# Dense stage of a graph-network kernel: the edge terms computed in two column groups, and the load of x issued behind another store

## The chip, the cores and the metric

The kernel runs on one core of one Trainium2 chip. The metric is device time in microseconds (us) of one execution. The engines of a core work beside each other and wait for one another through semaphores: TensorE (PE in the rows; PEld is its weight load), VectorE (DVE), ScalarE (ACT), GpSimd (POOL), and SyncE, whose queue (SPq) issues most DMAs.

## The reference

The reference takes 50000 nodes with 256 features each, 12500 edges sorted by destination, and features per edge. It chains two layers, each followed by a residual sum and a layer norm:

```python
edge_index = jnp.stack([src, dst])
x = _layernorm(x + _L0_gnn_ref(edge_index, x, ln_w, ln_b, W1, att_src1, att_dst1, b1, W2, att_src2, att_dst2, b2))
x = _layernorm(x + _L1_gnn_ref(x, edge_index, edge_attr_256, W1, b1, W2, b2, gamma, beta))
```

`_L0_gnn_ref` is a layer norm and two graph attentions (8 heads of 64, then 1 head of 256) with an ELU between them. Every node has a loop to itself beside the given edges. The score of an edge and a head is leaky_relu(a_src[source] + a_dst[destination]), with a_src and a_dst linear in the normed features of a node; scores pass a softmax over the edges with one destination, and the shares weigh the sum of the sources' rows. `_L1_gnn_ref` adds relu(x[src] + edge_attr) per destination to x, runs a two-layer MLP, adds the residual and norms. All is float32.

## The kernel before, in words

Only a quarter of the 50000 nodes can be the end of an edge. So the kernel first computes, in its **dense stage** (`dense`, line 984), the result of every node as if it had no edge but its own loop; later stages (`gat1_softmax`, `gat1_messages`, `gat2_...`, `gine`) redo the nodes that edges reach and overwrite their rows.

**Tiling of the dense stage.** The nodes are cut into 98 groups of up to 512 (four per partition). Each engine walks over steps; in step c it does a fixed list of stages, each for group c minus a lag, and the order of that list is written out by hand in one `each_group(...)` call per engine. Steps are a hardware loop of four steps per turn with the ends unrolled. Two engines never share a program: they meet through semaphores alone.

A group passes: load of x (SP, L1093, tile `dense_x`); sums for the norm (`x_sums` on DVE, L1419); normed x (`norm_x` on ACT); its transposes (`turn_x` on PE, L1143, reading `dense_xn`); a split of the transposed x into a high and a low part for fp32r products (`xt_hi` on ACT, `xt_lo` on DVE, L1455); the first weight (`gat1(0)` to `gat1(3)`, L1164 to L1166); ELU in parts on ACT, DVE and POOL (`elu_lo_of`, L1381, is a subtraction on POOL); the second weight (`gat2`, L1194 to L1201, reading `elu_hi` and `elu_lo`); the row `dense_y` (`make_y`, L1489), its norm, the transposes of the normed row (`turn_x1`), their split (`zt_hi`, and `zt_lo` on DVE, L1465), the MLP (`mlp_hidden`, `mlp_out`), the row `dense_v` (`make_v`, L1509), its gain (`gain`, L1519), and the last norm and store.

`turn_x` and `turn_x1` write the same two banks of PSUM. That is why `turn_x` of group c waits (`after(pe, zt_lo_set, item, -3)`) until DVE has read group c-3 out of these banks by its two `zt_lo` (L1465). These two instructions stand on DVE behind `x_sums`, `v_sums`, `ends_sums_of`, `gain` and others, in this order:

```python
(6, make_v(0)), (0, x_sums), (6, v_sums), (1, ends_sums_of), (2, elu_of(0)), (1, ends_variance), (7, shift_of("s")),
(6, gain), (4, lo_of_x1(0)), (5, lo_of_hidden(0)), (1, ends_shift_of), (2, elu_of(3)), (0, shift_of("x")), (5, lo_of_x1(1))
```

(`lo_of_x1(1)` stands first in the list of the next step.)

**The edges in the dense stage.** Group c also carries tile c of 128 edges. POOL gathers the rows of x of the 128 sources and of the 128 destinations (`edge_ends`); they are normed, turned by four PE transposes (`turn_ends`, L1236), copied to `ends_t` by ACT (`copy_ends`), and stored (`store_turned`, L1114, `ht_dram`). `terms_of_ends` (L1243) multiplies them by the 16 attention columns `a1n` (8 heads, source and destination): one product of 16 columns by 256 moving columns (128 sources, then 128 destinations) per half of the features, in plain fp32. ACT copies the 16x256 result to `edge_terms` (L1348) and SP stores it (L1120, `terms_dram`). `mlp_hidden(0)` reuses the bank afterwards. `gat1_softmax` loads all terms at its start (L663) and adds them on DVE (L634).

**SP's queue.** SP is in order; each DMA instruction waits for its semaphore before it is issued. `load` of group c waits until `dense_y` of group c-4 is made, since `dense_x` has four buffers. `store_terms` waits for ACT's copy, `store_out` for the last norm, `store_h2` (`dense_h`) for ACT's copy, `store_x1` for the norm of y.

**DVE and `dense_v`.** `make_v` of a group waits until the store of group c-2's `dense_v` (two buffers) has landed.

Of the kernel before, what the change touches and what calls it, by code (L numbers as in the profile page):

```python
# [36 lines left out]
P = 128  # L37
# [96 lines left out]
def build(nc, x, src, dst, edge_attr, ln_w, ln_b, g_w1, att_src1, att_dst1, g_b1, g_w2, att_src2,  # L134
# [14 lines left out]
    with ctx:  # L149
# [8 lines left out]
        k.ends_dram = nc.dram_tensor("ends_dram", [T, P, 2 * P], F32).ap()  # L158
        k.terms_dram = nc.dram_tensor("terms_dram", [T, 2 * H, 2 * P], F32).ap()
        k.fix_dram = nc.dram_tensor("fix_dram", [T, P, D], F32).ap()  # L160
# [16 lines left out]
        k.ones = sb("ones", [P, P], F32R)  # L177
        k.a1n = sb("a1n", [P, KC, 2 * H])
        k.fix_bias = sb("fix_bias", [P, D + 2], F32R)
# [58 lines left out]
def prepare(nc, k, src, dst, ln_w, ln_b, g_w1, att_src1, att_dst1, g_b1, g_w2, att_src2, att_dst2,  # L238
# [5 lines left out]
    with ctx:  # L244
# [99 lines left out]
        @block.gpsimd  # L344
        def _(pool):
            nc.gpsimd.memset(rows[:, 0, :], 0)
            nc.gpsimd.memset(rows[:, 1, :], NO_NODE)
            nc.gpsimd.memset(rows[:, 2, :], 2 * NO_NODE)
            nc.gpsimd.memset(rows[:, 3, :], NO_NODE).then_inc(tab_set[0], 1)
            nc.gpsimd.memset(k.ident[:, :], 0.0).then_inc(ident_set[0], 1)  # L350
            pool.wait_ge(ident_set[0], 1)
            nc.gpsimd.affine_select(out=k.ident[:, :], in_=k.ident[:, :], compare_op=ALU.not_equal,
                                    fill=1.0, base=0, pattern=[[-1, P]], channel_multiplier=1)\
                .then_inc(ident_set[0], 1)
            nc.gpsimd.memset(k.half[:, :], -0.5)
            nc.gpsimd.memset(k.eps[:, :], LN_EPS)
            nc.gpsimd.memset(k.minus_one[:, :], -1.0)
            nc.gpsimd.memset(ones_f[:, :], 1.0)
            nc.gpsimd.memset(k.ones[:, :].bitcast(F32), 1.0)
            nc.gpsimd.memset(k.fix_bias[:, :].bitcast(F32), 0.0)  # L360
            nc.gpsimd.memset(k.row_bias[:, :, :, :].bitcast(F32), 0.0).then_inc(ones_set[0], 1)
            nc.gpsimd.memset(k.prev_col[:, :], -1.0).then_inc(prev_set[0], 1)

        @block.vector
        def _(dve):
# [83 lines left out]
            is_end = k.ident[:, P - 1:P]  # L449
            link(v.tensor_tensor(a1_rest[:, :], a1_const[:, :], k.a1n[:, KC - 1, :], ALU.subtract))  # L450
            link(v.scalar_tensor_tensor(k.a1n[:, KC - 1, :], a1_rest[:, :], is_end, k.a1n[:, KC - 1, :], ALU.mult, ALU.add))

# [156 lines left out]
def gat1_softmax(nc, k):  # L609
# [4 lines left out]
    with ctx:  # L614
        link_sem, terms_in = sem("link"), sem("terms_in")
        shifted, exps_set, shares_set, shares_turned, tables_set = (
            sem("shifted"), sem("exps_set"), sem("shares_set"), sem("shares_turned"), sem("tables_set"))
        terms = sb("terms", [T, 2 * H, 2, P])
        scores = sb("scores", [T, 2, H, P])
# [9 lines left out]
        def _(dve):  # L629
            link = Link(dve, link_sem)  # L630

            dve.wait_ge(terms_in[0], 16)
            for j in range(2):
                last = dve.tensor_tensor(scores[:, j, :, :], terms[:, 0:H, j, :], terms[:, H:2 * H, 1, :], ALU.add)  # L634
            link(last)
# [25 lines left out]
        @block.sync  # L661
        def _(sp):
            sp.dma_start(terms[:, :, :, :].rearrange("t n j e -> t (n j e)"),  # L663
                         k.terms_dram[:, :, :].rearrange("t n e -> t (n e)")).then_inc(terms_in[0], 16)
            sp.wait_ge(terms_in[0], 16)

# [317 lines left out]
def dense(nc, k, x, out):  # L984
# [13 lines left out]
    with ctx:  # L998
# [38 lines left out]
        ends_t = ring("ends_t", 2, [P, 2, KC, P])  # L1037
        edge_terms = ring("edge_terms", 2, [2 * H, 2, P])
        ends_sums, ends_ve, ends_rstd, ends_shift = (
# [49 lines left out]
        def _(sp):  # L1089
# [28 lines left out]
            def store_terms(item, p):  # L1118
                sp.wait_ge(terms_set.at(item), terms_set.count(item))
                sp.dma_start(k.terms_dram[bass.ds(item.index(), 1), :, :].rearrange("t n e -> (t n) e"),  # L1120
                             edge_terms[item.slot(2)][:, :, :].rearrange("n j e -> n (j e)"))\
                    .then_inc(terms_out.at(item), 16)

            each_group(sp, (0, load), (4, store_x1), (1, store_own), (1, store_turned), (1, store_terms),
                           (7, store_out), (3, store_h2))
            for back in range(4):
# [10 lines left out]
        def _(pe):  # L1137
# [102 lines left out]
            def terms_of_ends(item, p):  # L1240
                pe.wait_ge(ends_copied.at(item), ends_copied.count(item))
                for c in range(KC):
                    last = pe.matmul(hid_bank[0][0:2 * H, 0:2 * P], k.a1n[:, c, :], ends_t[item.slot(2)][:, :, c, :],  # L1243
                                     start=(c == 0), stop=(c == KC - 1))
                last.then_inc(terms_ps.at(item), 1)
# [6 lines left out]
        def _(act):  # L1252
# [91 lines left out]
            def copy_terms(item, p):  # L1344
                act.wait_ge(terms_ps.at(item), terms_ps.count(item))
                if item.follows(2):
                    act.wait_ge(terms_out.at(item - 2), terms_out.count(item - 2, 16))
                act.activation(edge_terms[item.slot(2)][:, :, :].rearrange("n j e -> n (j e)"),  # L1348
                               hid_bank[0][0:2 * H, 0:2 * P], ACT.Copy).then_inc(terms_set.at(item), 1)

# [803 lines left out]
```

## Time and profile before

| | |
|---|---|
| median of 3 runs | 3695.89 us (3695.43 to 3709.24) |
| the profiled execution | 3676.64 us, of which the span from first to last instruction is 3674.9 us |
| PE busy | 3117.1 us (85%) |
| DVE busy | 2900.6 us (79%) |
| ACT busy | 2246.3 us (61%) |
| POOL busy | 2408.6 us (66%) |
| granted TensorE clock, mean over the span | 0.946 of full speed |

The page also cuts the span into 40 slices of 92 us and gives each engine's busy share in tenths, and TensorE's granted clock in tenths of full speed:

```profile
PE   0899999999999999999999994499999801667986
DVE  3588888888888888888888886788888655876887
...
PEclk8899999999999999999999997699999955998999
```

The first slice is preparation; slices 1 to 23 (up to about 2270 us) are the dense stage, in which PE and its clock stand at 9, that is 90% or more; the rest are the stages for nodes with edges.

### The profile page before, as it was taken

How to read it: one execution, taken by the hardware profiler on the slowest of the kernel's cores; microseconds unless marked ns; L12 is line 12 of the kernel's file. 1: busy time of each engine (PE TensorE's matmuls, PEld its weight loads, DVE VectorE, ACT ScalarE, POOL GpSimd, SP SyncE). 2: the span in 40 equal slices, each digit the busy share in tenths (PEclk: the TensorE clock that was granted, in tenths of full speed). 3: DMA queues.
4: the chain of work that ended last, by engine and by line, in shares of the span. 5: the costliest groups of instructions: out<-in, count | busy, mean ns of one | idle time of the engine just before them, and what ended most of it. 6: DMA issues, size and time to landing. Idle time of an engine off the chain costs nothing. (4 is left out here: it accounts for less than half of the span.)

```text
span 3674.9 us, 67244 instructions
## 1 busy us (share of the span) xinstructions
PE 3117.1 (85%) x18439; PEld 2629.3 (72%) x18439; DVE 2900.6 (79%) x5977; ACT 2246.3 (61%) x4514; POOL 2408.6 (66%) x2429
## 2 busy tenths in 40 slices
PE   0899999999999999999999994499999801667986
PEld 0688888888888888888888884388888700336775
DVE  3588888888888888888888886788888655876887
ACT  0677777777777777777777773255555400664554
POOL 0577776767767677767777772266666573776886
PEclk8899999999999999999999997699999955998999
DMA  2333333333333333333433332134443332764443
GB/s 56 105 121 125 129 133 127 121 123 131 131 128 121 124 132 130 128 121 124 138 130 121 124 125 75 51 115 117 119 122 119 101 96 78 222 208 136 147 151 99
DMA packets 280905, 450.15 MB, mean 122 GB/s; under 512 B 34568, under 2 KB 195899, under 8 KB 280712
## 3 DMA queue, kind: packets, MB, share of 16 engines
q1 hardware_dynamic: 247882, 366.78, 29.8%
q0 software_dynamic: 32928, 82.38, 7.4%
q14 instruction: 68, 0.56, 0.0%
q8 instruction: 27, 0.44, 0.0%
HBM read 198.58 MB, written 258.02 MB: 124 GB/s over the span
## 5 line engine op out<-in xcount | busy, mean ns | idle before, releaser
L1381 POOL TENSOR_TENSOR dense_elu_lo<-dense_elu,dense_elu_hi 128x512 fp32r<-128x512 f32 x392 | 528.6, 1356 | 262.0 <-ACT dense_elu_hi L1314 261.5
L1200 PE MATMUL bank<-w_part,dense_elu_hi 128*128 128x256 f32 x1568 | 441.9, 282 | 0.0
L1201 PE MATMUL bank<-w_part,dense_elu_lo 128*128 128x256 f32 x1568 | 439.9, 281 | 0.0
L1199 PE MATMUL bank<-w_part,dense_elu_hi 128*128 128x256 f32 x1568 | 439.5, 280 | 0.0
L1371 POOL TENSOR_TENSOR dense_ve_rstd_shift<-dense_ve_rstd_shift,minus_half 128x4 f32<-128x4 f32 x392 | 399.3, 1019 | 32.7
L1164 PE MATMUL bank<-dense_xt_hi,w1n_part 128*128 128x512 f32 x784 | 320.6, 409 | 5.4 <-DVE dense_xt_lo L1455 5.0
L1166 PE MATMUL bank<-dense_xt_hi,w1n_part 128*128 128x512 f32 x784 | 312.1, 398 | 0.0
L1165 PE MATMUL bank<-dense_xt_lo,w1n_part 128*128 128x512 f32 x784 | 311.2, 397 | 0.0
L1314 ACT ACTIVATE dense_elu_hi<-dense_elu 128x512 fp32r<-128x512 f32 x392 | 244.4, 624 | 95.7 <-DVE dense_elu L1475 95.7
L1200 PEld LDWEIGHTS bank<-w_part,dense_elu_hi 128*128 128x128 f32 x1568 | 294.7, 188 | 8.8
L1201 PEld LDWEIGHTS bank<-w_part,dense_elu_lo 128*128 128x128 f32 x1568 | 296.5, 189 | 0.0
L1199 PEld LDWEIGHTS bank<-w_part,dense_elu_hi 128*128 128x128 f32 x1568 | 295.3, 188 | 0.0
L1475 DVE SCALAR_TENSOR_TENSOR dense_elu<-dense_elu,bank 128x512 f32<-128x512 f32 x392 | 265.0, 676 | 36.1 <-ACT dense_elu L1303 34.9
L1303 ACT ACTIVATE dense_elu<-bank,minus_one 128x512 f32<-128x512 f32 x392 | 254.3, 673 | 14.0 <-PE bank L1166 11.5
L1419 DVE BATCH_NORM_STATS2 dense_sums<-dense_v 128x6 f32<-128x512 f32 x392 | 257.5, 699 | 0.3
L1332 ACT ACTIVATE dense_edge_ends<-dense_edge_ends,dense_ends_shift,dense_ends_rstd 128x256 f32<-128x256 f32 x196 | 107.4, 595 | 215.2 <-DVE dense_ends_shift L1548 214.3
L1200 PE MATMUL bank<-mw_part,dense_hid_hi 128*128 128x256 f32 x784 | 222.4, 284 | 0.0
L1199 PE MATMUL bank<-mw_part,dense_hid_hi 128*128 128x256 f32 x784 | 222.3, 284 | 0.0
L1201 PE MATMUL bank<-mw_part,dense_hid_lo 128*128 128x256 f32 x784 | 221.3, 282 | 0.0
L1455 DVE TENSOR_TENSOR dense_xt_lo<-bank,dense_xt_hi 128x512 fp32r<-128x512 f32 x196 | 133.7, 682 | 110.8 <-ACT dense_xt_hi L1267 110.8
L1368 POOL TENSOR_SCALAR dense_ve_rstd_shift<-dense_sums 128x4 f32<-128x4 f32 x392 | 79.3, 202 | 215.0 <-DVE dense_sums L1419 197.8
L908 POOL TENSOR_TENSOR gat_messages_msg_lo<-gat_messages_msg,gat_messages_msg_hi 128x512 fp32r<-128x512 f32 x98 | 130.9, 1336 | 130.2 <-ACT gat_messages_msg_hi L853 130.1
(325 smaller groups left out, 10606.8 us busy)
## 6 DMA issues: line engine op xcount, KB each, us to landing
dense_x<-in_x SPq DMA_DIRECT2D x97, 512.0 KB
h_dram<-dense_h SPq DMA_DIRECT2D x97, 512.0 KB, 4.2
x_dram<-dense_y SPq DMA_DIRECT2D x97, 512.0 KB, 3.3
out<-dense_v SPq DMA_DIRECT2D x97, 512.0 KB, 2.7
ht_dram<-dense_ends_t SPq DMA_DIRECT2D x98, 256.0 KB, 2.0
gat_messages_ht<-ht_dram SPq DMA_DIRECT2D x98, 256.0 KB
x_own_dram<-dense_edge_ends SPq DMA_DIRECT2D x98, 128.0 KB, 2.8
ends_dram<-gat_messages_ends SPq DMA_DIRECT2D x98, 128.0 KB, 1.7
```

Of the source, the lines that this page charges most:

```text
L1164: pe.matmul(to, w[0][:, c, ch], chunk(hi[:, c, :, :]), start=(c == 0), stop=False)
L1165: pe.matmul(to, w[0][:, c, ch], chunk(lo[:, c, :, :]), start=False, stop=False)
L1166: last = pe.matmul(to, w[1][:, c, ch], chunk(hi[:, c, :, :]), start=False, stop=(c == KC - 1))
L1199: pe.matmul(part, hi[:, m, 2 * q + r, :], w[0][:, m, 0:D], start=False, stop=False)
L1200: pe.matmul(part, hi[:, m, 2 * q + r, :], w[1][:, m, 0:D], start=False, stop=False)
L1201: last = pe.matmul(part, lo[:, m, 2 * q + r, :], w[0][:, m, 0:D], start=False, stop=(r == 1 and m == chunks - 1))
L1303: act.activation(elu[item.slot(2)][:, m, :, 0:p], bank_cols(h_bank[m % 2], p), ACT.Exp, bias=k.minus_one[:, 0:1])\
L1314: act.activation(elu_hi[item.slot(2)][:, m, :, 0:p], elu[item.slot(2)][:, m, :, 0:p], ACT.Copy)\
L1371: pool.tensor_tensor(rstd[n][s][0:p, :], ve[n][s][0:p, :], k.half[0:p, :], ALU.pow)\
L1381: pool.tensor_tensor(elu_lo[s][:, m, :, 0:p], elu[s][:, m, :, 0:p], elu_hi[s][:, m, :, 0:p].bitcast(F32), ALU.subtract)\
L1419: last = dve.bn_stats(sums[n][s][0:p, q, :], two(t, q, p).rearrange("p r d -> p d r"))
L1475: dve.scalar_tensor_tensor(e, e, 1.0, bank_cols(h_bank[m % 2], p), ALU.min, ALU.max)\
```

## The change

Two edits in the dense stage, with what they bring along:

- The terms of the sources and of the destinations are computed apart, each as a product of 32 columns (16 real ones and 16 zeros) by 128 moving columns, the sources in columns 0 to 31 of the array and the destinations in columns 32 to 63 (`tile_position`). The results lie under each other in PSUM, 64 rows by 128, and ACT's copy and the DRAM tensor take that form. `a1n` grows to 32 columns and is zeroed at the start. `gat1_softmax` loads the terms by two DMAs instead of one and waits for both.
- In SP's list the load of x moves behind `store_own` and `store_turned`, ahead of `store_terms`. All other lags grow by one so that the order among the stores is kept: seen from the stores, the load of the next group is issued three DMAs earlier.

```diff
-        k.terms_dram = nc.dram_tensor("terms_dram", [T, 2 * H, 2 * P], F32).ap()
+        k.terms_dram = nc.dram_tensor("terms_dram", [T, 2, 32, P], F32).ap()
...
-        k.a1n = sb("a1n", [P, KC, 2 * H])
+        k.a1n = sb("a1n", [P, KC, 32])
...
+            nc.gpsimd.memset(k.a1n[:, :, :], 0.0)
...
-        terms = sb("terms", [T, 2 * H, 2, P])
+        terms = sb("terms", [T, 2, 2 * H, P])
...
-            dve.wait_ge(terms_in[0], 16)
+            dve.wait_ge(terms_in[0], 32)
             for j in range(2):
-                last = dve.tensor_tensor(scores[:, j, :, :], terms[:, 0:H, j, :], terms[:, H:2 * H, 1, :], ALU.add)
+                last = dve.tensor_tensor(scores[:, j, :, :], terms[:, j, 0:H, :], terms[:, 1, H:2 * H, :], ALU.add)
...
-            sp.dma_start(terms[:, :, :, :].rearrange("t n j e -> t (n j e)"),
-                         k.terms_dram[:, :, :].rearrange("t n e -> t (n e)")).then_inc(terms_in[0], 16)
-            sp.wait_ge(terms_in[0], 16)
+            for j in range(2):
+                sp.dma_start(terms[:, j, :, :], k.terms_dram[:, j, 0:2 * H, :]).then_inc(terms_in[0], 16)
+            sp.wait_ge(terms_in[0], 32)
...
-        edge_terms = ring("edge_terms", 2, [2 * H, 2, P])
+        edge_terms = ring("edge_terms", 2, [2 * 32, P])
...
-            each_group(sp, (0, load), (4, store_x1), (1, store_own), (1, store_turned), (1, store_terms),
-                           (7, store_out), (3, store_h2))
+            each_group(sp, (5, store_x1), (2, store_own), (2, store_turned), (0, load), (2, store_terms),
+                           (8, store_out), (4, store_h2))
...
                 for c in range(KC):
-                    last = pe.matmul(hid_bank[0][0:2 * H, 0:2 * P], k.a1n[:, c, :], ends_t[item.slot(2)][:, :, c, :],
-                                     start=(c == 0), stop=(c == KC - 1))
+                    for j in range(2):
+                        last = pe.matmul(hid_bank[0][32 * j:32 * j + 32, 0:P], k.a1n[:, c, :], ends_t[item.slot(2)][:, j, c, :],
+                                         start=(c == 0), stop=(c == KC - 1), tile_position=(0, 32 * j))
...
-                act.activation(edge_terms[item.slot(2)][:, :, :].rearrange("n j e -> n (j e)"),
-                               hid_bank[0][0:2 * H, 0:2 * P], ACT.Copy).then_inc(terms_set.at(item), 1)
+                act.activation(edge_terms[item.slot(2)][:, :], hid_bank[0][0:2 * 32, 0:P], ACT.Copy)\
+                    .then_inc(terms_set.at(item), 1)
```

The constants of `a1n` are made in the preparation on its first 16 columns as before, and the store of the terms writes the new form of `terms_dram`.

## Rows read from the trace of the kernel before

**Rows 1.** Busy time by stretch (us from:to, length, then each engine), steady dense stage

```profile
170.00:2195.00 2025.00, 1985.49 (x12659) 1718.56 (x12657) 1704.79 (x3344) 1528.88 (x2973) 1443.03 (x1485) 1.00 0.36 127
```

**Rows 2.** Waits of PE, whole run: waited for, us in total, times, longest

```profile
PE bank L1143 <- DVE dense_zt_lo L1465: 39.4, 33, 1.9
```

**Rows 3.** Waits of all engines between 400 and 2100 us (78 groups)

```profile
DVE dense_hid_lo L1499 <- ACT dense_hid_hi L1323: 72.4, 78, 0.9
...
DVE dense_sums L1419 <- DMA dense_x<-in_x: 59.7, 73, 2.0
...
DVE dense_v L1509 <- DMA out<-dense_v: 33.7, 78, 1.1
```

**Rows 4.** PE in order of time: start, length, engine, line, count [idle before]

```profile
1019.89 1.06 PE L1143 MATMUL bank<-ident,dense_xn 128*128 128x128 f32 x8 [1.36 <-DVE dense_zt_lo L1465]
...
1041.05 0.29 PE L1201 MATMUL bank<-w_part,dense_elu_lo 128*128 128x256 f32 x1
1041.18 1.03 PE L1143 MATMUL bank<-ident,dense_xn 128*128 128x128 f32 x8
```

**Rows 5.** DVE in order of time, those two groups

```profile
1010.70 1.32 DVE L1419 BATCH_NORM_STATS2 dense_sums<-dense_x 128x6 f32<-128x512 f32 x2 [1.38 <-DMA dense_x<-in_x]
...
1014.50 2.71 DVE L1519 SCALAR_TENSOR_TENSOR dense_v<-dense_v,dense_sums,gamma 128x256 f32<-128x256 f32 x4
...
1021.85 0.68 DVE L1489 SCALAR_TENSOR_TENSOR dense_y<-bank,dense_x 128x512 f32<-128x512 f32 x1
...
1032.59 1.33 DVE L1419 BATCH_NORM_STATS2 dense_sums<-dense_x 128x6 f32<-128x512 f32 x2 [0.48 <-DMA dense_x<-in_x]
...
1036.40 1.68 DVE L1519 SCALAR_TENSOR_TENSOR dense_v<-dense_v,dense_sums,gamma 128x256 f32<-128x256 f32 x4
```

**Rows 6.** DVE, the first and the last of 33 long gains

```profile
246.04 1.33 DVE L1419 BATCH_NORM_STATS2 dense_sums<-dense_x 128x6 f32<-128x512 f32 x2 [1.02 <-DMA dense_x<-in_x]
...
249.85 2.70 DVE L1519 SCALAR_TENSOR_TENSOR dense_v<-dense_v,dense_sums,gamma 128x256 f32<-128x256 f32 x4
...
2034.59 1.33 DVE L1419 BATCH_NORM_STATS2 dense_sums<-dense_x 128x6 f32<-128x512 f32 x2 [0.84 <-DMA dense_x<-in_x]
...
2038.39 2.73 DVE L1519 SCALAR_TENSOR_TENSOR dense_v<-dense_v,dense_sums,gamma 128x256 f32<-128x256 f32 x4
```

**Rows 7.** POOL in order of time, the same two groups as Rows 5

```profile
1015.52 1.41 POOL L1381 TENSOR_TENSOR dense_elu_lo<-dense_elu,dense_elu_hi 128x512 fp32r<-128x512 f32 x1
...
1037.91 1.32 POOL L1381 TENSOR_TENSOR dense_elu_lo<-dense_elu,dense_elu_hi 128x512 fp32r<-128x512 f32 x1 [0.46 <-ACT dense_elu_hi L1314]
```

**Rows 8.** SP's queue in order of time: start, length, line, DMA

```profile
1022.20 0.33 SPq L1114 DMA_DIRECT2D ht_dram<-dense_ends_t  x1
1024.89 0.34 SPq L1120 DMA_DIRECT2D terms_dram<-dense_edge_terms  x1
1025.51 0.34 SPq L1105 DMA_DIRECT2D out<-dense_v  x1
...
1027.02 0.35 SPq L1093 DMA_DIRECT2D dense_x<-in_x  x1
```

**Rows 9.** PE in order of time around one group's terms

```profile
1043.43 0.39 PE L1165 MATMUL bank<-dense_xt_lo,w1n_part 128*128 128x512 f32 x1
1043.66 0.40 PE L1166 MATMUL bank<-dense_xt_hi,w1n_part 128*128 128x512 f32 x1
1043.99 1.04 PE L1243 MATMUL bank<-dense_ends_t,a1n 128*16 128x256 f32 x4
1044.96 0.50 PE L1194 MATMUL bank<-row_bias,ones 128*128 128x512 f32 x1
1045.29 0.28 PE L1199 MATMUL bank<-mw_part,dense_hid_hi 128*128 128x256 f32 x1
```

**Rows 10.** L1243 by kind: duration ns min/median/max, first and last start

```profile
L1243 PE MATMUL bank<-dense_ends_t,a1n x392: 378/379/635, 104.9 to 2196.0; 128*16 128x256 f32 x196
```

**Rows 11.** DVE in order of time, start of the softmax stage

```profile
2283.74 2.36 DVE L634 TENSOR_TENSOR gat_softmax_scores<-gat_softmax_terms 98x1024 f32<-98x1024 f32 x2 [16.56 <-DMA gat_softmax_terms<-terms_dram]
```

More of the change, by code:

```diff
@@ L449, in _ @@
             is_end = k.ident[:, P - 1:P]
-            link(v.tensor_tensor(a1_rest[:, :], a1_const[:, :], k.a1n[:, KC - 1, :], ALU.subtract))
-            link(v.scalar_tensor_tensor(k.a1n[:, KC - 1, :], a1_rest[:, :], is_end, k.a1n[:, KC - 1, :], ALU.mult, ALU.add))
+            link(v.tensor_tensor(a1_rest[:, :], a1_const[:, :], k.a1n[:, KC - 1, 0:2 * H], ALU.subtract))
+            link(v.scalar_tensor_tensor(k.a1n[:, KC - 1, 0:2 * H], a1_rest[:, :], is_end, k.a1n[:, KC - 1, 0:2 * H],
+                                        ALU.mult, ALU.add))
             link(v.tensor_tensor(prod[:, 0:D], k.att2[:, 0, :], k.att2[:, 1, :], ALU.add))
@@ L1119, in store_terms @@
                 sp.wait_ge(terms_set.at(item), terms_set.count(item))
-                sp.dma_start(k.terms_dram[bass.ds(item.index(), 1), :, :].rearrange("t n e -> (t n) e"),
-                             edge_terms[item.slot(2)][:, :, :].rearrange("n j e -> n (j e)"))\
+                sp.dma_start(k.terms_dram[bass.ds(item.index(), 1), :, :, :].rearrange("t j n e -> (t j n) e"),
+                             edge_terms[item.slot(2)][:, :])\
                     .then_inc(terms_out.at(item), 16)
-            each_group(sp, (0, load), (4, store_x1), (1, store_own), (1, store_turned), (1, store_terms),
-                           (7, store_out), (3, store_h2))
+            each_group(sp, (5, store_x1), (2, store_own), (2, store_turned), (0, load), (2, store_terms),
+                           (8, store_out), (4, store_h2))
             for back in range(4):
```

## The prediction

> **What bounds the kernel now.** I read the busy table by stretch first. In the steady dense stage, from 170 to 2195 us, PE is busy 1985.5 of 2025 us at the full granted clock (1.00, its 2.4 GHz level), DVE 1705, ACT 1529, POOL 1443 [rows 1]. So PE sets the pace, and it stands still for 39.5 us. The list of waits says where: `turn_x` (L1143) waits 33 times for DVE's `zt_lo`, 39.4 us in all, the longest 1.9 [rows 2]. These are all of PE's idle microseconds. PE at its floor needs 1985.5 / 93 = 21.35 us per group, with the 93 groups of this stretch.
>
> Why is `zt_lo` late only 33 times? The timelines of two neighbouring groups show it [rows 4, 5]. In the first, DVE waits 1.38 us for the load of x before `x_sums`, then its four `gain` take 2.71 us, and `turn_x` starts after 1.36 us of idleness. In the second the wait for x is 0.48 us, `gain` takes 1.68, and `turn_x` follows the last product at 1041.05 after 0.13 us, its ordinary spacing. The extra 1.03 us of `gain` belongs to POOL: its `elu_lo` runs from 1015.52 to 1016.93, in the middle of `gain` (1014.50 to 1017.21), and the last `gain` ends only behind it; in the second group `elu_lo` starts at 1037.91, when `gain` (to 1038.08) is all but done [rows 5, 7]. So a late x costs PE twice: the wait itself, and a push of `gain` into POOL's operation. Going through the timeline, 33 groups of the steady stage have a long `gain`, and each of them has a wait for x of 0.84 us or more (the first and the last of them stand in [rows 6]); every steady group with a wait under 0.84 has the short one and no stall of PE. I read it as a threshold: below 0.8 us the wait for x is hidden, above it PE loses the whole wait.
>
> **The load of x, moved.** Between 400 and 2100 us DVE waits 59.7 us for x, at most 2.0 at once [rows 3]. The load goes out at 1027.02, behind the stores of terms, out and h2; the store of turned ends goes out at 1022.20 [rows 8]. Behind it the load can be issued at 1022.53. It also needs `dense_y` of group c-4, whose second half DVE ends at 1021.85 + 0.68 = 1022.53 [rows 5]: the same moment. So it goes about 4.4 us earlier, over twice the longest wait for x. All waits for x in the steady stage go. Of the three DMAs it passes (terms, out, h2), terms cannot go before 1024.89 anyway, since it waits for ACT's copy; the load takes 0.35 us of the idle queue between 1022.53 and 1024.89, so behind it there is 2.0 us of slack before a late `dense_y` would hold up terms, out, h2 and x1 [rows 8]. Collisions of transfers: `make_v` on DVE already waits for the store of `dense_v`, 33.7 us over 78 groups, or 0.43 each [rows 3]. That store leaves 2.9 us behind the moved load instead of 1.5 us ahead of it. If it landed later by up to 0.9 us, `make_v(1)` would only eat the wait for ACT's `hid_hi` that follows it on DVE (72.4 / 78 = 0.93 each) [rows 3]. I take nothing for it; the bound is 0 to 0.9 us hidden, and from there on it delays `x_sums` as x does now.
>
> With x in time, DVE starts `x_sums` 0.48 and 1.38 us earlier in the two groups, `gain` ends before 1016.93 - 1.41 = 1015.52 (1014.50 - 1.38 + 1.68 = 1014.80), so POOL's operation no longer catches it, and `zt_lo` is ready 1.38 + 1.03 = 2.41 us earlier than now against a stall of 1.36. What is late next: nothing of this chain, it has 1.05 us in hand. Gain: 39.4 us. Bounds: 0, if another transfer takes x's place, and 39.5, all of PE's idle time in the stretch.
>
> **The terms.** Now one group's terms are four PE instructions (each plain fp32 product runs as two), 392 in the whole run, 378 ns each from start to end [rows 10]; four take 1.04 us, so they start (1.04 - 0.38) / 3 = 0.22 us apart, about 0.86 us for four [rows 9]. They are entered at 1043.99, where the spacing of the products before (1043.43 to 1043.66, 0.23) would give 1043.89, so 0.10 late; they are left at 1044.96, where 0.22 x 4 would give 1044.87, 0.09 late; and the next start is 0.33 instead of 0.23 behind. So the section holds 0.86 us of products and some 0.28 us of entry and exit.
>
> After, there are four products of 128 moving columns, eight PE instructions. The nearest row for one is `turn_x`, fp32 with 128 moving columns: eight in 1.03 us, the last 0.27 long, so (1.03 - 0.27) / 7 = 0.109 us apart [rows 4]. From here three values. One behind the other: 8 x 0.109 = 0.87, no gain. All in pairs: 4 x 0.109 = 0.44, a gain of 0.43. In the order in which the code issues them (both halves of the sources' product, then both of the destinations', twice) with starts kept in order, only neighbours of different column groups overlap: second half of the sources with first half of the destinations, and so on, three times. That is 8 - 3 = 5 slots, 0.545 us, a gain of 0.32. The trace of before has no product in a second column group, so none of the three is shown; below nothing, a change of column group could cost what entry and exit cost now (0.28 each, three changes, 0.84 us per group). I take the middle one, 0.32, since it needs only that neighbours in different columns overlap. PE is the bound in all 93 groups between 170 and 2195 us once the stalls are gone: 93 x 0.32 = 29.8 us. Bounds: +78 (0.84) and -40 (0.43).
>
> The Trainium skill bears on this in two places. TensorEngine Tiling (Array Packing), Key Properties, says that changing the tiling mode drains the array while another tile of the same mode does not; by that the 0.28 us of entry and exit stay as they are and nothing is added between the column groups. TensorE: Matmul & The Clock Gate, Measured speedup vs the span model, gives 2.38 times for three column tiles; an estimate from it for two, at the same share of 0.79 of the ideal, is 1.59 times, which would make 0.54 of 0.86 us. No row here shows either.
>
> Do other engines follow a PE that needs 21.0 instead of 21.35 us per group? DVE is busy 1705 / 93 = 18.3, ACT 16.4, POOL 15.5 us per group [rows 1], and DVE's 0.93 us before `hid_lo` [rows 3] is a wait for what PE starts, so it shrinks by the 0.32 and remains. ACT's copy of the terms gets half as many columns, in the right direction.
>
> **Costs at nothing.** The memset of `a1n` lies in the preparation beside the loads of weights. The 64 zero-padded rows make the terms' store 32 KB instead of 16, in a queue with room. The softmax stage waits for its load of the terms: 16.56 us of DVE, which then starts at 2283.74 [rows 11]. The same bytes now come in two DMAs with pieces half as long; one more issue is 0.35 us [rows 8], and I bound the change by -1 and +1 us, value 0. The stages behind it are untouched.
>
> **Sum.** 39.4 + 29.8 = 69.2 us less. Against the profiled execution, 3676.6, that is 3607.4 us; the median of the three runs is 19.3 us higher, 3695.9, and by it I get 3626.7. I forecast 3626.
>
> **Rivals.**
> *The column groups run one behind the other.* For it: nothing in the trace shows overlap, and both groups use all 128 rows. Against: different columns share neither weights nor outputs. Then only the load pays: 3695.9 - 39.4 = 3656.
> *The load of x does not pay.* `dense_y` and the store before it leave no margin (both 1022.53), or the earlier load delays the store of `dense_v` by more than the 0.9 us hidden, and DVE is as late as now. Against: 2.0 us of slack on the queue, 4.4 us gained on a wait of at most 2.0. Only the terms are left: 3666.
> *Slower: each change of column group drains the array.* Place: between L1243's products, three times per group. Price: as entry and exit now, 0.28 us each, on top of eight products in a row: 93 x 0.85 = +79, less 39.4 from the load, 3736. It decides from 39.4 / 93 = 0.42 us per group, that is 0.14 us per change. For it: the 0.28 us at the border of this very section. Against: that border is between 128 and 16 columns, not between two positions of one width.
> *New collisions.* DVE comes up to 2 us earlier against POOL, and another POOL operation stretches a DVE one as `elu_lo` does now, with PE stalling about as often: 33 x 1.2 us back, and with serial columns nothing is left, 3696. Against: groups of today that wait hardly at all for x show no stall.
>
> **Chances.** Forecast with overlap of the columns (in part or in full) and x in time 0.55; serial columns 0.18; load without effect 0.07; draining columns 0.10 (of which a little, with a small price, is still faster); collisions that eat it 0.10. A difference of 0.5% is 18 us, about what a measurement of this kernel can tell from none. Faster by more 0.82, within it 0.10, slower 0.08. The range: the low end is full pairing (-40.0), the load (-39.4) and some of the 19 us between profile and median, 3600; the high end takes in serial columns (3656) and the terms alone (3666): 3668.
>
> **What would show it.** The load: L1093 in SP's queue right behind L1114, no DVE wait for `dense_x`, no `gain` of 2.7 us, no PE wait for `zt_lo`; `make_v`'s wait for the store near 0.43. The terms: eight L1243 instructions, 0.97 us now from their first start to L1194's, then 0.65 with five slots, 0.54 with four, 0.98 in series, 1.8 if drained. The steady period 21.0 us. I am wrong if PE waits at a new place, or if that section does not shrink.

## The result and the profile after

The changed kernel takes 3598.5 us (median of 4 runs, 3594.4 to 3601.7) against 3702.3 us of the kernel before beside it (3695.4 to 3709.2). The ratio is 0.972, with a 95% interval of 0.970 to 0.974: 104 us faster, where 69 were forecast. It lies 1.5 us below the low end of the range. On a second occasion it took 3594.3 us against 3702.7 us (0.971, 0.969 to 0.973).

The profiled execution of the changed kernel takes 3594.4 us (span 3592.6). From the page of the changed kernel, the span in 40 slices: PE, DVE and the granted clock, each digit a tenth:

```profile
PE   0799999999999999999999991899999602658986
DVE  3588888888888888888888886787888555867887
...
PEclk8899999999999999999999995899999855989999
```

The busy table by stretch of the changed kernel, steady dense stage (columns as in [rows 1]; the last three figures are granted clock, DMA share and GB/s):

```profile
170.00:2100.00 1930.00, 1930.00 (x12966) 1712.34 (x12965) 1674.19 (x3325) 1510.96 (x2961) 1429.35 (x1480) 1.00 0.39 134
```

PE is busy in all of the 1930 us. PE's wait for `zt_lo` [rows 2] is gone from the list of waits of the changed kernel, and so is, in the steady stage, DVE's wait for x [rows 3]. Two of DVE's waits between 400 and 2050 us (79 groups) in the changed kernel's list:

```profile
DVE dense_v L1512 <- DMA out<-dense_v: 72.0, 79, 1.1
...
DVE dense_hid_lo L1502 <- ACT dense_hid_hi L1326: 28.6, 77, 0.5
```

The wait for the store of `dense_v` grew from 0.43 to 0.91 us each, the wait for `hid_hi` behind it shrank from 0.93 to 0.37 [rows 3]: DVE spends the time that it now waits for the store out of the wait that follows, and nothing of it reaches PE.

SP's queue in the changed kernel, in order of time (columns as in [rows 8]):

```profile
921.00 0.33 SPq L1116 DMA_DIRECT2D ht_dram<-dense_ends_t  x1
921.60 0.35 SPq L1095 DMA_DIRECT2D dense_x<-in_x  x1
923.60 0.49 SPq L1122 DMA_DIRECT2D terms_dram<-dense_edge_terms  x1
924.29 0.43 SPq L1107 DMA_DIRECT2D out<-dense_v  x1
925.15 0.33 SPq L1099 DMA_DIRECT2D h_dram<-dense_h  x1
```

PE in the changed kernel, in order of time around the same group's terms (columns as in [rows 9]):

```profile
921.08 0.40 PE L1168 MATMUL bank<-dense_xt_hi,w1n_part 128*128 128x512 f32 x1
921.40 0.63 PE L1246 MATMUL bank<-dense_ends_t,a1n 128*32 128x128 f32 x8
921.96 0.50 PE L1196 MATMUL bank<-row_bias,ones 128*128 128x512 f32 x1
922.30 0.29 PE L1201 MATMUL bank<-mw_part,dense_hid_hi 128*128 128x256 f32 x1
```

The load goes out 0.60 us behind the store of turned ends, in a gap of the queue; terms still wait for ACT's copy. The section of the terms, from their first start to L1196's, is 0.56 us instead of 0.97. Less about 0.1 us of exit, that is four slots of 0.11 us, not the five that I took.

One DVE operation got slower. The shift of the ends by kind (duration ns min/median/max), in the kernel before:

```profile
L1548 DVE SCALAR_TENSOR_TENSOR dense_ends_shift<-dense_ends_sums,dense_ends_rstd x98: 138/149/1252, 101.7 to 2190.5; 128x2 f32<-128x2 f32 x98
```

And in the changed kernel:

```profile
L1551 DVE SCALAR_TENSOR_TENSOR dense_ends_shift<-dense_ends_sums,dense_ends_rstd x98: 151/364/1240, 101.6 to 2103.3; 128x2 f32<-128x2 f32 x98
```

With x in time DVE comes to it while POOL's `elu_lo` still runs, in nearly every steady group, and it ends just behind that. It costs DVE 0.2 us per group and PE nothing.

### The profile page after: what moved, and what is told of

Its sections match the earlier page's. It is cut to its first block and busy times, and to the rows that moved or that the text cites. A ratio compares the mean times of both kernels' runs of the same rounds, so it can differ in the third digit from the quotient of the medians.

```text
span 3592.6 us, 68072 instructions
## 1 busy us (share of the span) xinstructions
PE 3063.7 (85%) x18831; PEld 2630.0 (73%) x18831; DVE 2875.1 (80%) x5977; ACT 2233.9 (62%) x4514; POOL 2399.8 (67%) x2430
## 5 line engine op out<-in xcount | busy, mean ns | idle before, releaser
L1384 POOL TENSOR_TENSOR dense_elu_lo<-dense_elu,dense_elu_hi 128x512 fp32r<-128x512 f32 x392 | 519.9, 1335 | 256.7 <-ACT dense_elu_hi L1317 256.6
L1201 PE MATMUL bank<-w_part,dense_elu_hi 128*128 128x256 f32 x1568 | 441.2, 281 | 0.0
L1168 PE MATMUL bank<-dense_xt_hi,w1n_part 128*128 128x512 f32 x784 | 310.2, 396 | 0.0
L1201 PEld LDWEIGHTS bank<-w_part,dense_elu_hi 128*128 128x128 f32 x1568 | 296.8, 189 | 0.0
L1201 PE MATMUL bank<-mw_part,dense_hid_hi 128*128 128x256 f32 x784 | 221.7, 283 | 0.0
L1393 POOL TENSOR_TENSOR dense_x1b<-dense_y,beta 128x1024 f32<-128x1024 f32 x98 | 215.2, 2196 | 0.0
L1287 ACT ACTIVATE dense_v<-dense_v,dense_ve_rstd_shift 128x256 f32<-128x256 f32 x392 | 202.9, 596 | 12.7 <-DVE dense_ve_rstd_shift L1429 12.7
```

The costliest lines, as they stand in the source:

```text
L1168: last = pe.matmul(to, w[1][:, c, ch], chunk(hi[:, c, :, :]), start=False, stop=(c == KC - 1))
L1201: pe.matmul(part, hi[:, m, 2 * q + r, :], w[0][:, m, 0:D], start=False, stop=False)
L1384: pool.tensor_tensor(elu_lo[s][:, m, :, 0:p], elu[s][:, m, :, 0:p], elu_hi[s][:, m, :, 0:p].bitcast(F32), ALU.subtract)\
```

## The experiments

Eleven runs, each timed in rounds with the kernel before on the same chip; two of them repeat the kernel before and the changed one. The measure used below beside the time is the stretch from the first to the last `turn_x`, 97 periods, in the view of that line by kind (duration min/median/max, first and last start):

```profile
L1143 PE MATMUL bank<-ident,dense_xn x784: 234/273/445, 97.8 to 2193.3; 128*128 128x128 f32 x194, 84*128 84x84 f32 x2
```

This is the trace of before: 2095.5 us. The changed kernel has 97.7 to 2106.1, or 2008.4.

**The kernel before once more** (no edit).

> The kernel before, unchanged, profiled again beside timed runs. Open: the timed runs of before are some 20 to 30 us above its profiled execution (3676.6), those of after are not. Theory L (late x varies): the surplus is more or longer waits of DVE for x, and so more PE waits for zt_lo: the new profile shows PE waiting for zt_lo for clearly more than 39.4 us (about 55 to 65 us if the profiled time is near 3700), with the period of a group without a stall still 21.25 us. Rival P (the profiled execution is simply faster or the surplus lies in the later stages): PE's wait for zt_lo is again near 39 us and the dense stage takes as long as in the trace of before.

Measured: 3704.1 us (ratio 1.001, 0.999 to 1.002); its profiled execution takes 3708.2. PE's wait in the list of waits of this run:

```profile
PE bank L1143 <- DVE dense_zt_lo L1465: 55.6, 44, 2.1
```

And its `turn_x` by kind:

```profile
L1143 PE MATMUL bank<-ident,dense_xn x784: 234/273/447, 98.6 to 2215.6; 128*128 128x128 f32 x194, 84*128 84x84 f32 x2
```

44 stalls instead of 33, 55.6 us instead of 39.4, and the stretch of `turn_x` is 2117.0 us instead of 2095.5. So 21.5 of the 31.6 us between the two profiled executions of one and the same kernel lie where theory L puts them, and 16.2 of these stand in the list of waits. About 9 us more lie behind the last `turn_x`, and what they are stays open: over all thirteen traces that part takes 1481.6 to 1494.7 us whatever the edit, and the trace of before has the shortest. That the stalls come with x arriving later is the trace's; why x arrives later in one execution than in another is open too.

This trace also shows a third price of a late x. PE of the same run in order of time around a long stall:

```profile
299.64 1.85 PE L1143 MATMUL bank<-ident,dense_xn 128*128 128x128 f32 x8 [1.84 <-DVE dense_zt_lo L1465]
301.29 1.06 PE L1236 MATMUL bank<-ident,dense_edge_ends 128*128 128x128 f32 x4
```

The busy table of the stretch ahead of that start and of the one behind it, the granted clock third from last:

```profile
296.00:299.60 3.60, 1.80 (x16) 1.59 (x14) 3.60 (x8) 1.10 (x2) 1.94 (x3) 1.00 0.00 0
299.70:303.10 3.40, 3.40 (x15) 3.20 (x16) 3.37 (x8) 1.83 (x4) 1.48 (x1) 0.51 0.00 0
```

Behind this stall of 1.84 us the clock falls to its lower level, 1.2 GHz, for the next group's transposes: the eight `turn_x` take 1.85 us instead of 1.03 [rows 4]. It happens three times in this run (the others behind waits of 1.81 and 1.88 us) and once in the trace of before. Not every long stall is followed by it. The longest of this run:

```profile
1561.22 1.06 PE L1143 MATMUL bank<-ident,dense_xn 128*128 128x128 f32 x8 [2.06 <-DVE dense_zt_lo L1465]
```

And the busy table of the stretch behind its start:

```profile
1561.30:1564.70 3.40, 3.40 (x21) 2.51 (x22) 3.37 (x8) 3.00 (x6) 1.51 (x1) 1.00 0.10 39
```

The clock stays at 2.4 GHz. What decides between the two is not shown.

**The load alone**: SP's list as in the changed kernel, the rest as before.

> The load of x moved, the terms as before. Theory: every PE wait for zt_lo goes, all long gains go, the period is 21.25 us in every steady group; the profiled time is 3676.6 - 39.4 = 3637, and against the timed runs of before the gain is larger than 39 us if these hold more stalls (theory L: 55 to 65 us). Rival (both edits only pay together): the time is within 10 us of before.

Measured: 3637.1 us against 3702.7, ratio 0.983 (0.981 to 0.985): 65.7 us faster. No wait of PE for `zt_lo`, none of DVE for x, first to last `turn_x` 2048.1 us. Against the trace just shown (2117.0) that is 68.9 us, of which the waits in the list are 55.6. The rest is what the list doesn't count. A stalled start also loses the overlap with the product before it. In the trace of before, the last product ahead of the stall of 1.36 us in [rows 4] is

```profile
1018.25 0.28 PE L1201 MATMUL bank<-w_part,dense_elu_lo 128*128 128x256 f32 x1
```

`turn_x` starts 1.64 us behind it, 0.12 being the ordinary spacing, so 0.16 us are lost beside the wait, and as much at the median of the stalls: 7 us for 44. The slow clock behind three of them adds about 5 us, an estimate from 3.4 us at half speed each.

**The terms alone**: everything else as changed, the load where it was.

> The terms in two column groups, the load of x where it was. Theory: PE's own work per group falls by 0.43 us (20.82 us in a group without a stall), 40 us over the 93 steady groups; but the stalls stay, and they may grow, since the wait for x is measured against a PE that is 0.43 us faster: between 20 and 45 us faster than before. Rival A (additive): exactly 40 us faster. Rival B (the load had to be moved first): the stalls grow by what PE gains and the time is within 10 us of before.

Measured: 3680.7 us against 3702.7, ratio 0.9945 (0.993 to 0.996): 22.0 us faster, and not the 40 of rival A.

PE's wait in the list of this run:

```profile
PE bank L1145 <- DVE dense_zt_lo L1468: 67.3, 52, 2.1
```

PE's own work fell, and the stalls grew from 55.6 to 67.3 us: a faster PE reaches the same late x sooner.

**Both again**: the changed kernel beside these three.

> The changed kernel, unchanged, beside the two halves on the same chip. Theory: its gain over before is the sum of the two halves within 10 us (both lie at different places of PE's cycle). Rival: it is larger than the sum by the stalls that terms_only still has.

Measured: 3594.3 us, 108.4 faster. The halves add up to 65.7 + 22.0 = 87.7, 20.7 less than both together: the parts are not additive. The rival has the direction, but not the size, since the excess is what the stalls had grown by in the run of the terms alone (67.3 - 55.6 = 11.7 us in the lists of waits; the other 9 us are not traced) and not all the stalls that this run still has. Once the load is moved, the terms are worth 3637.1 - 3594.3 = 42.7 us; before it, 22.0.

**A load moved by one place**: ahead of the store of h2 only.

```diff
-            each_group(sp, (0, load), (4, store_x1), (1, store_own), (1, store_turned), (1, store_terms),
-                           (7, store_out), (3, store_h2))
+            each_group(sp, (5, store_x1), (2, store_own), (2, store_turned), (2, store_terms),
+                           (8, store_out), (0, load), (4, store_h2))
```

> The kernel before with the load of x moved ahead of the store of h2 alone (behind the stores of terms and out). It is issued about 1 us earlier and its transfer no longer stands behind the 512 KB of h2. Theory (threshold at a wait for x of 0.84 us): the longest waits for x, 2.0 us, fall under it, no PE wait for zt_lo is left, the time is that of the moved load alone (3637) within 5 us. Rival (the whole 4.4 us are needed): a part of the stalls stays, 10 us or more above 3637.

Measured: 3637.8 us against 3695.3, ratio 0.984 (0.982 to 0.986). That is the time of the load alone, 3637.1; from the first to the last `turn_x` it is 2049.7 us against 2048.1. One stall is left in the whole run, and it shows the threshold again: the one wait for x over 0.84 us comes with the one long gain. DVE in order of time:

```profile
629.39 1.32 DVE L1419 BATCH_NORM_STATS2 dense_sums<-dense_x 128x6 f32<-128x512 f32 x2 [1.37 <-DMA dense_x<-in_x]
...
633.20 2.69 DVE L1519 SCALAR_TENSOR_TENSOR dense_v<-dense_v,dense_sums,gamma 128x256 f32<-128x256 f32 x4
```

And PE's wait in the list of the same run:

```profile
PE bank L1143 <- DVE dense_zt_lo L1465: 1.3, 1, 1.3
```

**POOL's subtraction later**: the kernel before, with one stage moved on POOL.

```diff
-            each_group_unrolled(pool, (0, rstd_of("x")), (1, rstd_of_ends), (2, elu_lo_of(1)), (6, rstd_of("v")),
+            each_group_unrolled(pool, (0, rstd_of("x")), (1, rstd_of_ends), (6, rstd_of("v")), (2, elu_lo_of(1)),
...
```

> The kernel before with one stage moved on POOL: elu_lo(1) behind rstd of v instead of ahead of it, so that it starts about 1.2 us later, behind the gains of DVE. The load of x and the terms stay as before. Theory (a stall of PE is a late x of 0.84 us or more plus 1.03 us that POOL's elu_lo adds to the last gain): the gains of 2.7 us vanish, the waits of DVE for x stay (some 60 to 100 us), and PE's wait for zt_lo falls from 55.6 us in 44 stalls by 44 x 1.03 = 45 us to about 10 us; the kernel is 40 to 50 us faster than before. Rival (the late x alone makes the stall; the long gain is a bystander): stalls and time as before, within 10 us.

Measured: 3711.5 us against 3695.3, ratio 1.004 (1.003 to 1.006): slower, a miss. The long gains did go; PE waits for `zt_lo` 62.2 us in 81 stalls, and the timeline of this run, first DVE's, shows why:

```profile
1069.88 1.66 DVE L1519 SCALAR_TENSOR_TENSOR dense_v<-dense_v,dense_sums,gamma 128x256 f32<-128x256 f32 x4
...
1072.06 0.68 DVE L1499 SCALAR_TENSOR_TENSOR dense_hid_lo<-bank,dense_hid_hi 128x512 fp32r<-128x512 f32 x1
1072.66 1.02 DVE L1548 SCALAR_TENSOR_TENSOR dense_ends_shift<-dense_ends_sums,dense_ends_rstd 128x2 f32<-128x2 f32 x1
```

POOL's at the same time:

```profile
1069.97 0.94 POOL L1407 TENSOR_TENSOR dense_ends_rstd<-dense_ends_ve,minus_half 128x2 f32<-128x2 f32 x1 [1.09 <-DVE dense_ends_ve L1542]
...
1072.38 1.28 POOL L1381 TENSOR_TENSOR dense_elu_lo<-dense_elu,dense_elu_hi 128x512 fp32r<-128x512 f32 x1
```

An operation on 2 elements, 0.15 us otherwise, ends at 1073.68, right behind POOL's at 1073.66. The block had moved from the gain to the next DVE operation that has two inputs in SBUF, and there it struck every steady group, not only the late ones. `lo_of_hidden` ahead of it (L1499), with one input in PSUM, ran on beside POOL at its usual 0.68 us. And not every POOL operation holds DVE: the gains, two inputs in SBUF, start during L1407, which works on 2 elements, and keep their 0.48 us each (four in 1.66).

**Both clear of each other**: the same, and DVE's two small shifts right behind the gains.

```diff
...
-                            (6, gain), (4, lo_of_x1(0)), (5, lo_of_hidden(0)), (1, ends_shift_of), (2, elu_of(3)),
-                            (0, shift_of("x")))
+                            (6, gain), (1, ends_shift_of), (0, shift_of("x")), (4, lo_of_x1(0)), (5, lo_of_hidden(0)),
+                            (2, elu_of(3)))
```

> The kernel before (load and terms as they were) with POOL's elu_lo(1) moved behind rstd of v, as in the run pool_later, and on DVE the two small shifts (of the ends and of x) moved right behind the gains, so that they are done before elu_lo starts. In pool_later the long gains had gone, but the shift of the ends (two inputs in SBUF, like the gain) had grown from 0.15 to 1.02 us in its place. Theory (a DVE operation with two inputs in SBUF waits for the end of POOL's subtraction that runs at its start; those with one input in PSUM do not): neither gains nor shifts are stretched, the waits of DVE for x stay, PE's wait for zt_lo is about 10 us instead of 55.6, and the kernel is 35 to 50 us faster than before, nearly what the moved load gives. Rival (the late x alone costs the 40 to 60 us): within 15 us of before.

Measured: 3657.6 us against 3700.2, ratio 0.987 (0.984 to 0.991): 42.6 us faster with x as late as ever. `zt_lo`, with one input in PSUM, now starts during POOL's subtraction in nearly every group, and its longest takes 0.69 us. DVE's wait for x in the list of waits of this run:

```profile
DVE dense_sums L1419 <- DMA dense_x<-in_x: 91.5, 90, 4.3
```

And PE's:

```profile
PE bank L1143 <- DVE dense_zt_lo L1465: 8.5, 19, 1.1
```

The edit gives by itself 42.6 of the 65.7 us that the load gives, so about two thirds of those were a late x pushing DVE into POOL's operation. In the lists of waits the share is larger: 8.5 us are left of 55.6. What is left fits the prediction's 1.05 us in hand: the longest wait for x in the steady stage, 2.12 us, makes the longest stall, 1.06. The remaining 23 us by time are more than these stalls, and where the rest of them lies is not traced. The comparison joins runs that were not timed beside each other, and is good to some 10 us.

**One column group**: the load moved, the terms cut into the same four products of 128 moving columns, all in the first column group.

```diff
-                for c in range(KC):
-                    last = pe.matmul(hid_bank[0][0:2 * H, 0:2 * P], k.a1n[:, c, :], ends_t[item.slot(2)][:, :, c, :],
-                                     start=(c == 0), stop=(c == KC - 1))
+                for j in range(2):
+                    for c in range(KC):
+                        last = pe.matmul(hid_bank[0][0:2 * H, j * P:(j + 1) * P], k.a1n[:, c, :],
+                                         ends_t[item.slot(2)][:, j, c, :], start=(c == 0), stop=(c == KC - 1))
```

> The moved load, and the terms as four products of 128 moving columns, 16 columns wide, all in the first column group (first both of the sources, then both of the destinations). Theory: without a second column group the eight PE instructions start 0.11 us apart, the section from their first start to the next product takes about 0.97 us as in the kernel before, the period is 21.25 us, and the time is that of the moved load alone (3637) within 6 us, so the gain of the terms is the overlap of the column groups and not the smaller products. Rival (smaller products are cheaper by themselves): the period is below 21.1 us.

Measured: 3637.8 us against 3695.3, ratio 0.984 (0.983 to 0.986); first to last `turn_x` 2048.6 us, against 2048.1 of the load alone. Smaller products by themselves give nothing. PE in order of time:

```profile
915.31 1.05 PE L1244 MATMUL bank<-dense_ends_t,a1n 128*16 128x128 f32 x8
916.29 0.50 PE L1194 MATMUL bank<-row_bias,ones 128*128 128x512 f32 x1
```

**The loops exchanged**: the changed kernel with `for j` outside and `for c` inside.

> The changed kernel with the two loops of the terms exchanged: both products of the sources (columns 0 to 31), then both of the destinations (columns 32 to 63). Theory A (starts are kept in the order of the products, and only neighbours of different column groups overlap): only the second product of the sources and the first of the destinations run beside each other, three slots of 0.22 us instead of two, a period of 20.81 + 0.22 = 21.03 us, 93 x 0.22 = 20 us slower than the changed kernel (3614). Theory B (each column group has its own order, and the groups run beside each other whatever the order of issue): the same starts in pairs as in the changed kernel, period 20.81 us, time 3594. Theory C (overlap only when the very next instruction changes the group, half by half): period 21.1 us, 3625.

Measured: 3588.1 us against 3695.3, ratio 0.971 (0.969 to 0.972), the ratio of the changed kernel; first to last `turn_x` 2009.0 us against 2008.4. PE in order of time:

```profile
900.43 0.64 PE L1246 MATMUL bank<-dense_ends_t,a1n 128*32 128x128 f32 x8
900.99 0.50 PE L1196 MATMUL bank<-row_bias,ones 128*128 128x512 f32 x1
```

Theory B, since A would be 20 us slower and C 31: sources and destinations run beside each other, though both products of the sources are issued ahead of both of the destinations. The eight starts come in four pairs, 0.01 us within a pair.

**Full width**: the load moved, the terms in two products of 256 moving columns, with `a1n` padded by zeros to 128 columns and the output 128 rows high.

> The moved load, the terms as before in two products of 256 moving columns, but 128 columns wide (16 real, 112 zero). Theory (the 0.10 us before and 0.19 us behind the terms are the border between the array in full width and in a tiling of 32 columns): both go, the period falls from 21.25 to about 20.97 us, 93 x 0.28 = 26 us faster than the moved load alone, 3611. Rival (they are the border between fp32 and fp32r products): the period is 21.25 or more, 3637 or more, since the weights to load are eight times as wide.

Measured: 3603.4 us against 3700.2, ratio 0.973 (0.969 to 0.977); some 34 us faster than the load alone, which was timed on another occasion (3637.1), and 31.7 by the stretch of `turn_x` (2016.4 against 2048.1), though all of the array's columns are loaded for 16. The theory had 26 us; the rows below show 0.30 us per group, 28 us, and the rest is not traced. PE in order of time:

```profile
903.18 0.39 PE L1168 MATMUL bank<-dense_xt_hi,w1n_part 128*128 128x512 f32 x1
903.42 1.02 PE L1245 MATMUL bank<-dense_ends_t,a1n 128*128 128x256 f32 x4
904.09 0.58 PE L1196 MATMUL bank<-row_bias,ones 128*128 128x512 f32 x1
904.51 0.28 PE L1201 MATMUL bank<-mw_part,dense_hid_hi 128*128 128x256 f32 x1
```

The entry is now 0.24 us behind L1168, the ordinary spacing, instead of 0.33; from L1168 to L1201 it takes 1.33 us, against 1.63 before (1043.66 to 1045.29 in [rows 9]) and 1.22 in the changed kernel. So the 0.28 us that I read at the border (0.30 by these rows) belong to the switch between full width and a narrow tiling, not to the switch between fp32 and fp32r products.

**Four column groups**: the changed kernel with sources and destinations each in two halves of 64 moving columns, in columns 0, 32, 64 and 96; the softmax stage loads them by four DMAs.

```diff
-                    for j in range(2):
-                        last = pe.matmul(hid_bank[0][32 * j:32 * j + 32, 0:P], k.a1n[:, c, :], ends_t[item.slot(2)][:, j, c, :],
-                                         start=(c == 0), stop=(c == KC - 1), tile_position=(0, 32 * j))
+                    for q in range(4):
+                        last = pe.matmul(hid_bank[0][32 * q:32 * q + 32, 0:P // 2], k.a1n[:, c, :],
+                                         ends_t[item.slot(2)][:, q // 2, c, q % 2 * P // 2:(q % 2 + 1) * P // 2],
+                                         start=(c == 0), stop=(c == KC - 1), tile_position=(0, 32 * q))
```

> The changed kernel with the terms in four column groups: sources and destinations, and each in two halves of 64 moving columns. Sixteen PE instructions instead of eight. Theory (groups run beside each other, time goes by the moving columns of one group): the section of the terms shrinks by half of its 0.44 us of products, period 20.81 - 0.2 = 20.6 us, 93 x 0.2 = 19 us faster than the changed kernel (3575), less up to 2 us for two more DMAs and shorter pieces in the softmax stage. Rival (the number of instructions sets the time, at about 0.027 us each for product and weight load): the section stays at 0.44 us or grows, 3594 or more.

Measured: 3573.0 us against 3700.2, ratio 0.965 (0.961 to 0.969), the fastest of all: 127.2 us below the kernel before beside it, where the changed kernel was 108.4 below its own (0.971, 0.969 to 0.973). The two were not timed beside each other; their traces, both without stalls, give 1988.5 and 2008.4 us from the first to the last `turn_x`, 19.9 less. PE in order of time:

```profile
911.51 0.43 PE L1248 MATMUL bank<-dense_ends_t,a1n 128*32 128x64 f32 x16
911.87 0.50 PE L1198 MATMUL bank<-row_bias,ones 128*128 128x512 f32 x1
```

The section is 0.36 us, against 0.56 with two groups and 0.98 with one in the run with one column group. Sixteen instructions are no burden yet.

## Why the prediction was wrong

The direction and the mechanism of the load held, and of the terms the overlap of column groups, but not its order. The gain was 104 us where the sum had 69, so the time lies 27 us under the forecast and 1.5 us under the range. Two terms of the sum were too small: the load's, by 26 us, and the terms', by 13 us, the second because the order of starts was wrong. Both misses add to 39 us on the median of the second occasion, where the gain was 108 us.

*What bounds the kernel*: held. PE fills the steady stage once the stalls are gone. Its floor was read 0.1 us too high: groups without a stall take 21.25 us in the trace of before; the 21.35 still hold the lost overlap and the slow clock.

*The load, the threshold and POOL*: held as mechanisms. The second trace of the kernel before has 44 long gains for its 44 stalls, each behind a wait for x of 0.84 us or more; the load moved by one place shows that a small shift is enough, and the run with both clear of each other puts POOL's part at two thirds or more. *The price of the load was mis-sized*: 39.4 us forecast, 65.7 measured. I took the waits of the one profiled execution as the kernel's own, although it stood 19.3 us below the median of the runs, and then carried these 19.3 us over to the forecast as a constant. They were no constant: in the second trace, 31.6 us slower, 21.5 are in the stretch of `turn_x` and go with more of the very stalls that the change removes (55.6 us in 44 stalls); the rest is the part behind the dense stage, which was at its shortest in the trace that I read. I had even read the threshold, which turns a small delay of x into a large loss; a term behind a threshold varies from run to run and needed a range of its own upward. Two smaller pieces were left out: 0.16 us of lost overlap per stall and the clock's fall behind some long ones. With them even the trace that I read holds 2095.5 - 2048.1 = 47.4 us and not 39.4. That the load alone ends at 3637.1, just where 3676.6 - 39.4 puts it, is luck: these 8 us and the unusually short part behind the dense stage cancel.

*The terms*: the step that failed here is the order of starts, "only neighbours of different column groups overlap", with five slots and 0.32 us. The two column groups run beside each other in full, four slots, the period falls from 21.25 to 20.81 us, whatever the order of issue (the loops exchanged). Term: 29.8 us forecast, 42.7 measured with the load moved. I had that case as an end of the range, not as the value. Four slots of 0.11 are 0.44 us of products. The estimate of 0.54 us, from the figure for three tiles in TensorE: Matmul & The Clock Gate, Measured speedup vs the span model, of the Trainium skill, was too high as well.

*The sum*: adding was right for both edits together, since the terms were priced with the stalls gone: 65.7 + 42.7 = 108.4. It would have misled for the terms by themselves, which give 22.0, since the stalls grow to 67.3 us in 52 waits.

*Costs at nothing*: held. The store of `dense_v` lands later and eats the wait for `hid_hi`, as bounded. DVE's wait for the terms in the softmax stage is 16.8 us, against 16.56 [rows 11].

*The rivals*: serial columns, draining between column groups and a load without effect are out. New collisions are real as a mechanism (POOL's subtraction later), and this change meets a small one: the shift of the ends takes 0.36 us instead of 0.15 beside `elu_lo`, and PE does not wait for it. TensorEngine Tiling (Array Packing), Key Properties, of the Trainium skill says that a change of the tiling mode drains the array and a change of tile does not; the traces agree on both: the terms start 0.24 us behind the product before them in full width and 0.32 us in the narrow tiling, and within it the starts of the two column groups lie 0.01 us apart.

## What to carry to other kernels

If the profiled execution is faster than the timed runs, ask which stall could vary before you treat the difference as a constant; stalls behind a threshold are the first suspects, and the change may be worth more than that profile shows. Two gains on one critical engine add only when the waits between them are gone: remove the wait first, then shorten the work. Narrow products between wide ones (16 columns here) can go side by side in column groups, and where that can't be done, padding them to the full width can be cheaper than the switch of tiling: here it gave some 32 to 34 us where two column groups gave 43.

## What the runs showed of the hardware

- Column groups run in parallel almost without loss in plain fp32: section of the terms 0.97, 0.56 and 0.36 us for one, two and four groups, with 4, 8 and 16 instructions (0.98 for one group with 8).
- Entering and leaving a narrow tiling between full-width products costs about 0.3 us (1.63 against 1.33 us from L1168's start to L1201's, 256 moving columns in both).
- A DVE operation with two inputs in SBUF that starts during POOL's 1.3 us subtraction of 512 elements ends only behind it: 0.15 us became 1.02, 0.48 became about 1.5. One with an input in PSUM is not held (0.68 us as ever), and POOL's L1407 on 2 elements (0.94 us) does not hold the gains. SBUF — State Buffer, SBUF: two separate sides, of the Trainium skill describes it as an exclusive lock on the ports that the two share, held for the whole instruction. The traces agree for the subtraction; beside L1407 they show no hold.
- Behind PE's stalls of 1.81, 1.84 and 1.88 us in the second trace of the kernel before, and of 1.93 us in the first, the granted clock was at its 1.2 GHz level for some 3.4 us. Behind one of 1.74 us in the first trace and one of 2.06 us in the second it stayed at 2.4 GHz, so the length of the stall alone does not tell which it will be.
